# A convolution, a masked attention and data-chosen attention and feed-forward steps: VectorE copies and maximises the scores in one instruction, and the steps are pipelined over groups

**Trace summary.** One profiled execution on the slowest core, in us unless ns is written; L12 is line 12 of the kernel. 1 busy time (PEld: TensorE's weight loads), 2 busy tenths in 40 slices (PEclk: granted clock), 3 DMA queues, 4 the chain that ended last, 5 costly groups with the idle time before them and its releaser, 6 DMA issues.

```text
span 189.7 us, 4344 instructions
## 1 busy us (share of the span) xinstructions
PE 154.7 (82%) x1443; PEld 96.2 (51%) x1447; DVE 113.0 (60%) x261; ACT 91.7 (48%) x183; POOL 63.2 (33%) x157
## 2 busy tenths in 40 slices
PE   7999997779509899996998886898759986898750
PEld 5779754235405565564543554565315664565410
DVE  1463668929968579468417355497662255588661
ACT  3474511327602424464317448865741448865640
POOL 2770000000915796602300076755000167754000
PEclk9999999999955899999559999999995599999995
DMA  4900000000000000000001000000010000000003
GB/s 140 338 22 0 0 3 3 0 0 3 3 0 2 0 3 0 0 3 26 3 0 28 0 3 0 0 3 2 3 26 2 0 0 0 0 0 0 0 0 114
DMA packets 3019, 3.48 MB, mean 18 GB/s; under 512 B 505, under 2 KB 2361, under 8 KB 3002
## 3 DMA queue, kind: packets, MB, share of 16 engines
q1 hardware_dynamic: 2858, 3.00, 5.0%
q10 hardware_dynamic: 144, 0.25, 0.3%
HBM read 2.73 MB, written 0.53 MB: 17 GB/s over the span
## 4 chain that ended last, share of the span: by engine, by line
PE 54%; DVE 24%; ACT 8%; issue 7%; POOL 3%; DVEq 2%; ACTq 0%; POOLq 0%
PE bank L568 7%; PE bank L550 6%; PE bank L636 6%; DVE sinv L1326 6%; PE bank L582 5%; ACT shifted L950 4%; PE bank L834 4%; PE bank L588 4%; DVE mem L1279 4%; PE bank L654 3%; PE bank L533 3%; POOL shifted L453 2%; PE bank L621 2%; PE bank L778 2%; PE bank L616 2%
## 5 line engine op out<-in xcount | busy, mean ns | idle before, releaser
L453 POOL TENSOR_SCALAR shifted<-shifted,nmax 128x256 f32<-128x256 f32 x96 | 44.7, 484 | 43.3 <-DVE nmax L1321 33.2
L963 ACT ACTIVATE big<-bank 128x512 f32<-128x512 f32 x48 | 27.6, 602 | 21.7 <-PE bank L568 21.7
L1321 DVE TENSOR_REDUCE nmax<-shifted 128x2 f32<-128x512 f32 x32 | 21.6, 684 | 22.3 <-ACT shifted L950 22.0
L568 PE MATMUL bank<-ident,shifted 128*128 128x128 f32 x192 | 26.9, 280 | 3.4 <-ACT big L963 2.7
L568 PEld LDWEIGHTS bank<-ident,shifted 128*128 128x128 f32 x192 | 20.5, 141 | 12.5 <-issue 8.0
L950 ACT ACTIVATE shifted<-bank 128x512 f32<-128x512 f32 x32 | 19.3, 604 | 9.7 <-PE bank L550 9.7
L1326 DVE RECIPROCAL sinv<-bank 128x256 f32<-128x256 f32 x12 | 21.0, 1751 | 3.0 <-PE bank L588 3.0
L1317 DVE CUSTOM_DVE_ANT_0 shifted<-bank,negm 128x256 f32<-128x256 f32 x32 | 11.3, 421 | 3.5 <-PE bank L550 3.4
L1101 ACT ACTIVATE big<-bank,wfs 128x512 f32<-128x512 f32 x16 | 9.9, 686 | 6.3 <-PE bank L834 6.3
L582 PE MATMUL bank<-big,v 128*32 128x256 f32 x192 | 12.9, 385 | 0.0
L588 PE MATMUL bank<-big,onesc 128*32 128x256 f32 x192 | 12.7, 381 | 0.0
(11 more groups left out here) (170 smaller groups left out, 227.6 us busy)
## 6 DMA issues: line engine op xcount, KB each, us to landing
xrev<-xrev_dram SPq DMA_DIRECT2D x1, 512.0 KB, 4.8
xin<-xtok_dram SPq DMA_DIRECT2D x1, 512.0 KB, 5.6
out_dram<-outT SPq DMA_DIRECT2D x2, 256.0 KB, 2.9
maskc<-maskc_dram SPq DMA_DIRECT2D x1, 256.0 KB, 5.4
kx<-kx_dram ACTq DMA_DIRECT2D x1, 248.0 KB, 3.1
wf<-wf_dram SPq DMA_DIRECT2D x3, 81.0 KB, 1.8
wx<-wx_dram SPq DMA_DIRECT2D x1, 216.0 KB, 4.0
constf<-constf_dram SPq DMA_DIRECT2D x1, 186.0 KB, 4.8
```

The lines of the kernel that those rows point to most:

```text
L453: last = nc.gpsimd.tensor_scalar(sh[b % NSH][:, ih, :], sh[b % NSH][:, ih, :], -1.0 if masked else 1.0, nmax[:, b, ih:ih + 1], ALU.mult, A ...
L568: mm = pe.transpose(bank[4 + b % 2][:, jh * S + ih * P:jh * S + (ih + 1) * P], sh[b % NSH][:, ih, jh * P:(jh + 1) * P], ident)
L963: nc.scalar.activation(flat(probT[b]), bank[4 + b % 2][:, :], ACT.Exp).then_inc(s_P, 1)
L1321: m = nc.vector.tensor_reduce(nmax[:, b, :], sh[b % NSH][:, :, :], AX.X, ALU.max, negate=True)
```

**Timings so far.**

| | before |
|---|---|
| time, median of 3 (us) | 191.63 (191.55 to 193.23) |
| the profiled execution: its own time / its span (us) | 191.55 / 189.7 |
| TensorE matmul busy | 154.7 us, 82%, 1443 instructions |
| VectorE busy | 113.0 us, 60%, 261 |
| ScalarE busy | 91.7 us, 48%, 183 |
| GpSimd busy | 63.2 us, 33%, 157 |
| chain that ended last, by engine | PE 54%, DVE 24%, ACT 8%, issue 7%, POOL 3% |

**Computes.**

```python
def step(h, p):
    op = jnp.argmax(h[0, 0, :NOPS])
    q = h @ p['wq'][op]
    k = h @ p['wk'][op]
    v = h @ p['wv'][op]
    attn = jax.nn.softmax(jnp.einsum('bqd,bkd->bqk', q, k) * scale, axis=-1)
    y = jnp.einsum('bqk,bkd->bqd', attn, v) @ p['wo'][op]
    h = jnp.where(p['am'][op], y, h)
    z = jax.nn.relu(h @ p['w1'][op] + p['b1'][op]) @ p['w2'][op] + p['b2'][op]
    h = jnp.where(p['fm'][op], z, h)
    return (h, None)
out, _ = jax.lax.scan(step, x, xs)
```

**Modification.**

- The learned attention has no score copy on ScalarE. VectorE's `tensor_tensor_reduce` copies each half of the scores from PSUM, negated, and takes the maximum, as in the masked attention (with a tile of zeros for the mask).
- TensorE's order is written out for each step. When a step of kind 3 follows one of kind 3, groups 2 and 3 of the first one's feed-forward part are computed inside the second one's attention (mode 7), and the scores of the next step's group 0 are asked for before the last group is weighed.
- Token 0 of the next state, and so the next operation, is computed after sample 9 of the attention, no longer behind sample 14.
- Queries and values go through one PSUM bank (`TASKB`), weighted sums through one (`SUMB`); before, both went through banks 6 and 7 in turn. Queries and values are all drained by ScalarE. The hidden strips are drained by both engines.
- After a last step, the feed-forward part of groups 2 and 3 goes group by group, and VectorE adds each group to `outT`.
- In the masked attention the next group's scores are issued behind the second transposition of a group, and 2 warming matmuls are left of 6.

```diff
-                spare(bank[5], 6)
+                spare(bank[5], 2)
...
             for g in range(NG):
-                if g + 1 < NG:
-                    wait(pe, s_nm if masked else s_cp, base, GB * (g + 1) - (0 if masked else B))
-                    scores_pe(pe, range(GB * (g + 1), GB * (g + 2)), keys)
                 for q in range(GB):
                     turn_pe(pe, base, GB * g + q)
-                    if q == 1 and g:
-                        weigh_pe(pe, base, t, k0, g - 1)
+                    if q == 1:
+                        if g + 1 < NG:
+                            wait(pe, s_nm, base, GB * (g + 1))
+                            scores_pe(pe, range(GB * (g + 1), GB * (g + 2)), keys)
+                        if g:
+                            weigh_pe(pe, base, t, k0, g - 1)
...
+        TASKB, SUMB = bank[6], bank[7]
...
+            def lead(att, a, gen):
+
+                weight_products()
+                pe.wait_ge(s_even, gen)
+                pe.wait_ge(s_odd, gen)
+                diagonals_ready()
+                queries(0)
+                pe.wait_ge(s_qA, a + 1)
+                quad(0)
+                queries(1)
+                pe.wait_ge(s_qA, a + 2)
+                values_of(0)
+
+            def attend(att, a, r, gen, rl, ffn, pending):
+
+                turn(att, 0)
+                turn(att, 1)
+                wait(pe, s_nm, att, GB)
+                pe.wait_ge(s_qA, a + 2)
+                quad(1)
...
+                turn(att, 4)
+                if pending:
+                    pe.wait_ge(s_n, a)
+                pe.wait_ge(s_P, att + GB)
+                weigh(0)
+                turn(att, 5)
+                wait(pe, s_nm, att, 2 * GB)
+                if pending:
+                    strips((0, 1, 2, 3), (2, 3))
+                    turn(att, 6)
+                    relus_drained(rl, 2)
+                    output(2, 0)
+                    output(3, 1)
+                    pe.wait_ge(s_even, gen)
+                    pe.wait_ge(s_vA, a + 2)
+                    queries(2)
+                    turn(att, 7)
+                    pe.wait_ge(s_odd, gen)
+                    pe.wait_ge(s_qA, a + 3)
+                    quad(2)
+                    queries(3)
+                    pe.wait_ge(s_n, a + 1)
+                    pe.wait_ge(s_P, att + 2 * GB)
+                    weigh(1)
+                    pe.wait_ge(s_qA, a + 4)
+                    values_of(2)
+                    turn(att, 8)
...
+            def into_next(att, a, gen, rl):
+
+                wait(pe, s_nm, att, B)
+                pe.wait_ge(s_n, a + 2)
+                strips((0, 1, 2, 3), (0, 1))
+                third_weighted(att, a)
+                turn(att, 14)
+                pe.wait_ge(s_vA, a + 4)
+                weight_products()
+                relus_drained(rl, 2)
+                output(0, 0)
+                output(1, 1)
+                turn(att, 15)
+                diagonals_ready()
+                pe.wait_ge(s_even, gen + 1)
+                queries(0)
+                pe.wait_ge(s_odd, gen + 1)
+                pe.wait_ge(s_qA, a + NG + 1)
+                quad(0)
+                last_weighted(att, a)
+                queries(1)
+                pe.wait_ge(s_qA, a + NG + 2)
+                values_of(0)
+
+            def to_end(att, a, rl):
+
+                wait(pe, s_nm, att, B)
+                pe.wait_ge(s_n, a + 2)
+                strips((0, 1, 2, 3), (0, 1))
+                third_weighted(att, a)
+                turn(att, 14)
+                turn(att, 15)
+                relus_drained(rl, 2)
+                pe.wait_ge(s_n, a + 3)
+                strips((0, 1, 2, 3), (2,))
+                pe.wait_ge(s_P, att + B - 1)
+                output(0, 4)
+                last_weighted(att, a)
+                output(1, 5)
+                relus_drained(rl, 4)
+                output(2, 6)
+                pe.wait_ge(s_n, a + 4)
+                strips((0, 1, 2, 3), (3,))
+                relus_drained(rl, 6)
+                output(3, 7)
...
             def row_max(base, b, masked):
...
-                    wait(dve, s_cp, base, b + 1 - B)
-                    m = nc.vector.tensor_reduce(nmax[:, b, :], sh[b % NSH][:, :, :], AX.X, ALU.max, negate=True)
+                    dve.wait_ge(s_S, dve.snap(reg_scored))
+                    dve.reg_alu(reg_scored, reg_scored, 1, ALU.add)
+                for ih in range(NH):
+                    m = nc.vector.tensor_tensor_reduce(sh[b % NSH][:, ih, :], scores[:, ih * S:(ih + 1) * S],
+                                                       negm[:, ih, :] if masked else zeros[:, :], -1.0,
+                                                       -FLOOR if masked else LARGEST, ALU.add, ALU.min, nmax[:, b, ih:ih + 1])
                 m.then_inc(s_nm, 1)
...
+            def attend(att, a, r, hid, z, ffn, pending):
+
+                if pending:
+                    dve.wait_ge(s_y, a)
+                    nc.vector.reciprocal(sinv[:, 3, :], SUMB[:, S:2 * S]).then_inc(s_inv, 1)
+                    dve.wait_ge(s_inv, a)
+                    nc.vector.tensor_tensor(hT[:, 3, :], SUMB[:, 0:S], sinv[:, 3, :], ALU.mult).then_inc(s_n, 1)
+                row_maxima(att, 4, 5, 6, 7)
+                if pending:
+                    inverted(a, 1)
+                    hidden(hid, (0, 1, 2, 3), (2, 3))
+                    normed_group(a, 0, True)
+                    state(z, 2, 3, 1)
+                else:
+                    normed_group(a, 0)
+                row_maxima(att, 8, 9, 10, 11)
+                normed_group(a, 1)
+                row_maxima(att, 12)
+                if ffn:
+                    pick_op(r, TASKB)
+                row_maxima(att, 13, 14, 15)
```

More of the change, by code:

```diff
@@ L799, in _ @@
             scale(3)
[L801 to L810, removed]
@@ new lines, in diagonals_ready, with queries, values_of @@
+            def diagonals_ready():
+                pe.reg_alu(reg_wp, reg_wp, 2, ALU.add)
+                wp = pe.snap(reg_wp)
+                pe.wait_ge(s_bd2, wp)
+            def queries(g):
+                pe.matmul(TASKB[:, 0:S], bda[:, :], hT[:, g, :], start=True, stop=True).then_inc(s_q, 1)
+            def values_of(g):
+                for h in range(NH):
+                    mm = pe.matmul(TASKB[:, h * P:(h + 1) * P], hT[:, g, h * P:(h + 1) * P], bdv[:, :], start=True, stop=True)
+                mm.then_inc(s_v, 1)
@@ new lines, in quad, with turn, weigh @@
+            def quad(g):
+                scores_pe(pe, range(GB * g, GB * (g + 1)), hT)
+            def turn(att, b):
+                turn_pe(pe, att, b)
+            def weigh(g):
+                for jh in range(NH):
+                    for q in range(GB):
+                        b = g * GB + q
+                        pe.matmul(SUMB[q * C:(q + 1) * C, 0:S], v[:, jh, b, :], probT[b][:, jh, :],
+                                  start=(jh == 0), stop=(jh == NH - 1), tile_position=(0, q * C))
+                for jh in range(NH):
+                    for q in range(GB):
+                        mm = pe.matmul(SUMB[q * C:(q + 1) * C, S:2 * S], onesc[:, :], probT[g * GB + q][:, jh, :],
+                                       start=(jh == 0), stop=(jh == NH - 1), tile_position=(0, q * C))
+                mm.then_inc(s_y, 1)
@@ new lines, in strips, with output @@
+            def strips(banks, gs, before=None):
+                n = len(gs) * S
+                for q in range(GB):
+                    rows = slice(q * C, (q + 1) * C)
+                    if before and q == GB - 1:
+                        before()
+                    pe.matmul(bank[banks[q]][:, 0:n], w1r[rows, :], flat(hT[rows, gs[0]:gs[0] + len(gs), :]),
+                              start=True, stop=True, tile_position=(q * C, 0)).then_inc(s_hid, 1)
+            def output(g, into):
+                for q in range(GB):
+                    mm = pe.matmul(bank[into][q * C:(q + 1) * C, 0:S], w2s, relu[:, q, g, :],
+                                   start=True, stop=True, tile_position=(0, q * C))
+                mm.then_inc(s_z, 1)
@@ new lines, in attend @@
+            def attend(att, a, r, gen, rl, ffn, pending):
[4 more added lines that the diff above has]
+                quad(1)
+                if not pending:
+                    pe.wait_ge(s_vA, a + 1)
+                    queries(2)
+                turn(att, 2)
+                pe.wait_ge(s_qA, a + (2 if pending else 3))
+                pe.wait_ge(s_vA, a + 1)
+                values_of(1)
+                turn(att, 3)
+                turn(att, 4)
[13 more added lines that the diff above has]
+                    pe.wait_ge(s_vA, a + 2)
+                    queries(2)
+                    turn(att, 7)
[10 more added lines that the diff above has]
+                else:
+                    pe.wait_ge(s_qA, a + 3)
+                    quad(2)
+                    turn(att, 6)
+                    pe.wait_ge(s_vA, a + 2)
```

(189 more changed lines are left out.)

565 lines of the change are left out of this document (289 added, 276 removed).

**Predicted.** The prediction took TensorE, the busiest engine, as the bound, with gains only from its holes and low clock: 191.6 - 4.4 - 4.5 - 1.5 + 1 = 182.2 us, with 8 chances in 10 for 175.5 to 187.5.

**Outcome.** Slower: a run takes 16.2% more time than it did.

The changed kernel took 224.57 us (median, 220.47 to 226.41), beside 191.51 us (190.69 to 193.23) for the kernel before on the same chip: ratio 1.162, 95% interval 1.155 to 1.168, which is 31 us slower. The ratios in this document compare only the undisturbed runs of each kernel, so they can differ from the quotient of the two medians. The profiled execution took 223.6 us, with a span of 221.5 us.

A forecast was written before the change was run, and what follows sets the result against it.

The forecast's parts named there:

- 1 us of loss: Learned attention: the single PSUM bank for queries and values and the single one for weighted sums cost about 1 us.
- The way to the slow side that the prediction named: TensorE's fixed order waits for VectorE and one-bank drains; steps grow some 2 us, time 195; slower by over 1%: 0.07.
- The seam of the steps: Between the two learned attention steps: TensorE's 2.1 us idle and about 2.3 us of low clock go, gaining 4.4 us.
- Half of the holes inside the steps: Two learned attention steps: half of TensorE's 4.4 to 4.6 us of holes per 25 us stretch goes, gaining 4.5 us.
- off the path: Learned attention: VectorE's longer maxima add 2.5 us per step, without delaying the run as long as TensorE bounds.
- The comparison with the masked attention: Masked attention already works the new way, with TensorE busy 93% against 81 to 83% in the learned steps.
- The last stretch: End of the run: the last group alone in the tail shortens the last 6.7 us by about 1.5 us.
- The low clock: After the seam's idle time: TensorE's 4.7 us at granted clock 0.50, costing about 2.3 us, is taken away.

**Why the prediction was wrong.**

The prediction was 182.2 us, from 191.6, with a chance of 0.85 for faster. Measured were 224.6 us, 16% slower.

**The main cause of the outcome is the fetching of TensorE's instructions.** The change nearly triples the code of TensorE's loop (about 64 to 189 KB in the compiled program, 249 to 770 matmuls), because each combination of step and successor has its own body, and each pass jumps over the ones it doesn't need. At the jump from the first attention step to the second all engines are all but idle for about 16 us, while instruction packets come in, one of 16 KB about each 2.5 us; 5.2 us are lost at the jump into the last part, and the kernel runs on for 9.3 us behind the last result instead of 3.6. With the same steps executed, the code laid out in the order of the run and the unused bodies left out, the changed kernel's ratio to the kernel before fell from 1.162 to 0.996, about 32 us. And the kernel before became 12.4% slower (216.0 us beside 191.6) by 580 matmuls in its TensorE loop that never run.

**The failed step is a term that the sum doesn't have: what it costs to fetch the code.** The sum reckoned with durations and holes of instructions that run (4.4, 4.5 and 1.5 us of gain, 1 us of loss) and put the longer loop at nothing, without a reason. The runs showed about 32 us in its place. The way to the slow side that the prediction named, VectorE and one-bank drains holding TensorE back, with 195 us, was another mechanism. The warning stood in the page and the diff: the profile has instruction queues of its own, and the diff writes out one step in several variants inside a loop. The Trainium skill, "Runtime: NRT & Kernel Launch", section "Instruction fetch mechanics", says that a taken branch whose target isn't in the current window of two pages forces a fetch of the target page before execution goes on. The traces agree as to the stall. They show more than one page, for the several jumps of one seam: 7 packets of 16 KB and 17.5 us in the changed kernel, 6 packets and 12.9 us in the kernel before with the matmuls that never run.

**The seam of the steps, forecast at 4.4 us of gain (a hole of 2.1 us and 2.3 us of low clock): the hole went, and the gain was given back.** In the 5.8 us ahead of the second attention TensorE of the changed kernel has no hole left, at a granted clock of 0.78, and in the 7.2 us behind it the clock is 1.00, where the old kernel ran 4.7 us at 0.50 (stretch, length, busy time and instructions of PE, PEld, DVE, ACT and POOL, clock, DMA share, GB/s):

```profile
136.00:141.80 5.80, 5.80 (x60) 2.95 (x52) 3.80 (x7) 1.98 (x4) 0.00 (x0) 0.78 0.00 0
```

From the first queries of one attention to those of the next the changed kernel takes 35.9 us (105.91 to 141.83) where the old one takes 39.9. But the rest, without the two fetching holes, takes 48.3 us (141.83 to 212.16, less 22.0) where it took 40.8: the last weighing and two groups' feed-forward part had only been moved behind the seam. With the code in the order of the run, so without the holes, that rest took 46.8 us in the profiled run.

**Half of the holes inside the steps, forecast at 4.5 us: failed.** Outside the fetching holes TensorE is idle for 14.8 of 84.3 us; before it was idle for 15.6 of 80.8. The holes were moved, not filled. The forecast had also counted one hole twice: the 2.1 us at the seam are part of the 4.4 us of holes from 127 to 152 us, of which it took half once more, so that about 1 us of its 4.5 stood there already. The prediction saw that VectorE's maximum costs 2 x 421 ns instead of 684 and called it off the path. What it left out is that ScalarE's copies had freed the score banks while VectorE inverted sums. GpSimd waited for VectorE's maxima before the change too. But now VectorE alone frees the banks, and each reciprocal of 1.76 us with its product stands ahead of the next maxima. With the 8 reciprocals done twice, 14.0 us more for VectorE, the new order grew by 20.8 us and the old one by 11.3 (16.9 and 10.9 by the medians of all runs), both with their code in the order of the run. So the stretch from the sums to the new state, which VectorE works on, lies on the path, and more in the new order. Whether VectorE's queue or the single bank that holds the sums for that long makes the difference wasn't separated, nor how much of the missing gain goes to the single bank for queries and values. The comparison with the masked attention, where TensorE is busy to 93%, misled. That attention already worked in the new way, but its queries, keys and values are ready before it begins, and no hidden strips, state or choice of an operation come in between; what each of these is worth wasn't measured.

**The last stretch, forecast at 1.5 us: too large.** From the end of the third group's weighted sums to the last result it takes 11.2 us instead of 11.8. In `to_end` the last weighing waits until group 2 has left the single bank, and the reciprocal of 1.76 us then runs a second time in the open.

**The low clock, forecast as gone: it wasn't.** TensorE's busy time in the stretches outside the holes is 69.5 us for 679 matmuls against 65.3 for 673. The page has a granted clock of 0.5 for the end of the long hole and 0.7 for the slice behind it, and there eight transposes that take 1.0 to 1.1 us at full clock took 1.97. So a fetching hole costs its length, and then the return to full clock. With its code in the order of the run, so without the fetching holes, the changed kernel has low clock as well: the granted clock was 0.76 in the first 14.1 us of the first attention (105.9 to 120.0), in a run of 193.9 us.

Had fetching cost nothing, the forecast of 182.2 us would still have missed: the order alone comes out at 0.996 of the kernel before (0.988 to 1.004), and no better than the kernel before laid out in the same way (0.982, 0.970 to 0.994).

**What to carry to other kernels.**

Code in a loop is a resource like a buffer. Before steps are specialised by kind and successor, count the instructions of each engine's loop in the compiled program, executed or not, and look at the instruction queues in the profile. Put the variants that follow one another side by side, or share one body. And before a copy is folded into another engine's instruction, ask what else the copy did: here it freed PSUM banks while the other engine was busy with something else. When a test makes an instruction longer, ask which buffers it then holds longer.

**What the runs showed of the hardware.**

- TensorE's loop of about 64 KB of code (249 matmuls) jumped back and ran again without a 16 KB packet from 140 to 186 us. Loops of about 189 and 213 KB (770 and 829 matmuls) fetched 7 and 6 of them around the jump back and the jumps over code that isn't run. Where between the sizes it begins, and which of the jumps costs what, wasn't tried.
- The 16 KB packets of the long hole came about 2.5 us apart. Their own time on the queue is 3.6% of 16 engines over 18 us, 10.4 us in all or about 1.5 us each. Seven such packets are fewer bytes than the loop of 189 KB has, so it wasn't fetched as a whole in the hole.
- Leaving such a loop costs as well: behind the last result the three kernels with long loops ran on for 8.9 to 9.3 us, those with a short loop or with the code in the order of the run for 2.6 to 3.6 us.
- Unexecuted code on VectorE and ScalarE added nothing that could be measured beside TensorE's: the kernel before took 217.3 us with it (ratio 1.128) and 216.0 us without (1.124).
